# The early projections' product read from the bank, and the attention's rows scaled by ScalarE

## The diff under test

In the early projections (sequences 1 to 3) ScalarE no longer writes the biased half-argument out of the bank beside its tanh. It takes the tanh, then adds one to it in place in SBUF, and VectorE multiplies that with the bank itself, to which it adds the bias in the same instruction. A bank is given back after VectorE's product, not after the tanh. In the attention, the reciprocal of a row's sum stays on VectorE, and the multiplication of the 512 probabilities by it moves to ScalarE. The planner's entries change with both, and so the order that it gives all engines may change.

```diff
@@ free(): whose end gives a bank back
-        return ((("p_th", b, m), "act"),) if b else ((("p_ev", b, m), "dve"),)
+        return ((("p_th", b, m), "dve"),) if b else ((("p_ev", b, m), "dve"),)
@@ plan(): early projections
-                chain(20, ("p_th", b, n), [("act", 1.25), ("dve", 0.7)], (("p_cv", b, n), "pe"),
+                chain(20, ("p_th", b, n), [("act", 1.35), ("dve", 0.7)], (("p_cv", b, n), "pe"),
                       (("p_th", b, n - 1), "act") if n else None)
@@ plan(): attention
             row = chain(60, ("att_row", b, n), [("pe", 0.9), ("dve", 0.7), ("act", 0.8)], row)
-            row = chain(60, ("att_end", b, n), [("dve", 0.9), ("pe", 1.0), ("act", 0.6)], row)
+            row = chain(60, ("att_rec", b, n), [("dve", 0.15), ("act", 0.75)], row)
+            row = chain(60, ("att_end", b, n), [("pe", 0.8), ("act", 0.6)], row)
@@ TensorE, p_mm
                         if banks(b) <= n < UC:
-                            pe.wait_ge(*of("h_th" if b else "h_conv", b, n - banks(b) + 1))
+                            pe.wait_ge(*of("h_u" if b else "h_conv", b, n - banks(b) + 1))
...
                         elif n >= UC:
-                            pe.wait_ge(*of("h_th", b, n - banks(b) + 1))
+                            pe.wait_ge(*of("h_u", b, n - banks(b) + 1))
@@ ScalarE, p_th
                         if b:
-                            act.activation(ucb(b)[:, n, :], ps[:, bank(b, n), :], ACT.Identity, bias=c("conv_bA", n))
                             act.activation(ht[:, n % 2, :], ps[:, bank(b, n), :], ACT.Tanh, bias=c("conv_bA", n))\
+                                .then_inc(s["h_tanh"], 1)
+                            act.wait_ge(s["h_tanh"], UC * (b - 1) + n + 1)
+                            act.activation(ht[:, n % 2, :], ht[:, n % 2, :], ACT.Identity, bias=1.0)\
                                 .then_inc(s["h_th"], 1)
@@ ScalarE, attention
+                    elif t == "att_rec":
+                        act.wait_ge(*of("en_rec", b, n + 1))
+                        act.activation(erow, erow, ACT.Copy, scale=esum[:, n:n + 1]).then_inc(s["en_sc"], 1)
@@ VectorE, p_th
-                        silu("h", b, n, ht[:, n % 2, :], ucb(b)[:, n, :])
+                        if b:
+                            dve.wait_ge(*of("h_th", b, n + 1))
+                            dve.scalar_tensor_tensor(out=ucb(b)[:, n, :], in0=ps[:, bank(b, n), :], scalar=c("conv_bA", n),
+                                                     in1=ht[:, n % 2, :], op0=ALU.add, op1=ALU.mult).then_inc(s["h_u"], 1)
+                        else:
+                            silu("h", b, n, ht[:, n % 2, :], ucb(b)[:, n, :])
@@ VectorE, attention
-                    elif t == "att_end":
+                    elif t == "att_rec":
                         dve.wait_ge(*of("en_exp", b, n + 1))
                         dve.reciprocal(esum[:, n:n + 1], esum[:, n:n + 1]).then_inc(s["en_rec"], 1)
-                        dve.wait_ge(*of("en_rec", b, n + 1))
-                        dve.tensor_scalar(erow, erow, esum[:, n:n + 1], None, ALU.mult).then_inc(s["en_sc"], 1)
```

More of the change, by code:

```diff
@@ L398 @@
     [f"slot{i}" for i in range(NSLOT)] + ["pk_in", "eb_in", "memz", "pm_in", "aneg", "set"] +
-    ["u_out0", "u_out1", "z_out0", "z_out1", "t_out", "u_in", "z_in", "t_in", "diag", "wc",
+    ["u_out0", "u_out1", "z_out0", "z_out1", "t_out", "u_in", "z_in", "t_in", "diag", "wc", "h_tanh",
      "c_mm", "c_up", "c_conv", "c_u", "c_th", "c_tr", "c_tn", "c_bc", "h_zt"] +
```

## The computation

```python
u = silu(causal_conv1d(x @ w_in.T) + conv_b)     # first block, u: 512 tokens x 1024 channels
...
energy = einsum('bnd,bmd->bnm', query, key)      # fifth block, 512 x 512 for each sequence
attention = softmax(energy, axis=-1)
x_m = einsum('bln,bmn->blm', logits, attention)
```

## Where the time went without the edit

| what | value |
|---|---|
| median of three runs | 3143.95 us |
| the profiled execution's own time | 3147.43 us |
| its span in the profile | 3145.6 us |
| TensorE (PE) busy | 2488.8 us, 79% |
| VectorE (DVE) busy | 2437.4 us, 77% |
| ScalarE (ACT) busy | 1243.6 us, 40% |
| GpSimd (POOL) busy | 1061.8 us, 34% |
| granted TensorE clock, mean | 0.864 |
| scans, L1575 | 192, mean 4457 ns |
| chain that ended last | PE 39%, DVE 34%, issue 11%, ACT 9%, POOL 4%, DMA 3% |
| early tanh pass of ScalarE, L1195 | 24, mean 681 ns |
| the attention's exponential on ScalarE, L1391 | 16, mean 682 ns |

### Profiler output for the unedited kernel

The page is one execution under the profiler, slowest core; times in us unless marked ns, Lnnn a source line. Parts: engine busy times, 40 slices in busy tenths (PEclk is TensorE's granted clock), DMA queues, the critical chain, the costliest instruction groups (busy, mean ns, idle before and its releaser), DMA issues.

```text
span 3145.6 us, 20829 instructions
## 1 busy us (share of the span) xinstructions
PE 2488.8 (79%) x6508; PEld 1188.7 (38%) x6508; DVE 2437.4 (77%) x1856; ACT 1243.6 (40%) x1993; POOL 1061.8 (34%) x299
## 2 busy tenths in 40 slices
PE   4787989878959886779698876896887848969965
PEld 1234434323424443334244433342443324445532
DVE  5996898989979988899799889997998893121132
ACT  4333445544253453543534525534345332021222
POOL 1233343444424445424344454243444530000000
PEclk7886999888979998789799887897899869979986
DMA  3124436232213673022127640221265502216920
GB/s 130 35 80 151 135 109 209 80 124 80 60 34 111 201 235 123 25 101 63 37 84 226 222 138 25 87 67 40 90 198 182 164 0 87 71 44 226 294 66 14
DMA packets 160390, 350.11 MB, mean 111 GB/s; under 512 B 30680, under 2 KB 48088, under 8 KB 155608
## 3 DMA queue, kind: packets, MB, share of 16 engines
q1 hardware_dynamic: 134680, 271.89, 27.6%
q10 hardware_dynamic: 20480, 60.10, 5.1%
q0 software_dynamic: 5120, 16.78, 1.6%
HBM read 304.55 MB, written 61.73 MB: 116 GB/s over the span
## 4 chain that ended last, share of the span: by engine, by line
PE 39%; DVE 34%; issue 11%; ACT 9%; POOL 4%; DMA 3%; ACTq 0%; DVEq 0%; SPq 0%; POOLq 0%
DVE hb L1575 12%; PE ps L752 6%; PE ps L944 6%; PE ps L951 5%; DVE hb L1583 4%; DVE hb L1488 4%; PE ps L799 3%; PE ps L806 2%; POOL ya L1859 2%; PE ps L987 2%; PE ps L1078 2%; DMA ring<-in_w_edn 2%; PE ps L874 2%; PE ps L917 2%; DVE sm L1431 1%
## 5 line engine op out<-in xcount | busy, mean ns | idle before, releaser
L1859 POOL TENSOR_TENSOR ya<-ya,hb 128x2048 f32<-128x2048 f32 x188 | 857.2, 4560 | 1364.2 <-DVE hb L1575 1340.1
L1575 DVE TENSOR_TENSOR_SCAN hb<-da,hb 128x2048 f32<-128x2048 f32 x192 | 855.7, 4457 | 1.9 <-ACT da L1118 0.7
L1118 ACT ACTIVATE da<-dl,pk 128x511 f32<-128x511 f32 x768 | 489.0, 710 | 366.2 <-DVE hb L1575 359.2
L1488 DVE TENSOR_TENSOR hb<-du,ps 128x2048 f32<-128x2048 f32 x192 | 436.3, 2272 | 35.4 <-POOL ya L1859 26.2
L1583 DVE TENSOR_TENSOR hb<-hb,ps 128x2048 f32<-128x2048 f32 x192 | 437.7, 2280 | 3.6 <-PE ps L891 2.9
L799 PE MATMUL ps<-V,ring 128*128 128x512 f32 x512 | 243.6, 629 | 24.2 <-DVE V L1516 12.0
L752 PE MATMUL ps<-ring,hid 128*128 128x512 f32 x544 | 247.5, 611 | 4.2 <-DVE hid L1620 3.5
L968 PE MATMUL ps<-ring,hid 128*128 128x352 f32 x480 | 193.4, 486 | 13.1 <-DMA ring<-egu 6.9
L972 PE MATMUL ps<-ring,hid 128*128 128x352 f32 x480 | 189.5, 477 | 13.6 <-ACT X L1358 13.4
L987 PE MATMUL ps<-ring,X 128*128 128x512 f32 x360 | 186.7, 654 | 9.8 <-DMA ring<-in_w_edn 8.4
L944 PE MATMUL ps<-T,ring 128*128 128x512 f32 x352 | 170.7, 630 | 29.2 <-DVE T L1608 19.3
(11 more groups left out here) (270 smaller groups left out, 3446.0 us busy)
## 6 DMA issues: line engine op xcount, KB each, us to landing
ring<-egu SPq DMA_DIRECT2D x240, 352.0 KB, 3.9
ring<-in_w_edn SPq DMA_DIRECT2D x72, 512.0 KB, 5.3
ring<-in_w_fgu SPq DMA_DIRECT2D x44, 512.0 KB, 3.7
hid<-xrows SPq DMA_DIRECT2D x60, 256.0 KB, 4.1
yrows<-X ACTq DMA_DIRECT2D x60, 256.0 KB, 4.5
ring<-wc SPq DMA_DIRECT2D x24, 512.0 KB, 3.9
ring<-in_w_egu SPq DMA_DIRECT2D x24, 512.0 KB, 3.4
ring<-in_w_edn SPq DMA_DIRECT2D x60, 192.0 KB, 4.1
```

Of the source, the lines that this page charges most:

```text
L1118: i = act.activation(dav(n % 2)[:, k, 1:], dl[:, k, 1:], ACT.Exp, scale=Aneg[:, (4 * (u % 3 - 1) if u % 3 else UC) + k, m:m + 1])
L1488: dve.tensor_tensor(hbv(m % NHB), du[:, :, :], wide(ps[:, 5, :], 4), ALU.mult).then_inc(s["dbu"], 1)
L1575: dve.tensor_tensor_scan(hb[:, h, :], da[:, b % 2, :], hb[:, h, :], 0.0, ALU.mult, ALU.add)\
L1859: pool.tensor_tensor(sums, ya[:, :, :], hbv(m % NHB), ALU.add).then_inc(s["acc"], 1)
```

## Measured

About level: a run takes 0.31% less time than it did.

The changed kernel takes 3130.29 us, the median of 16 runs (3122.39 to 3137.96), against 3140.72 us for the kernel before (16 runs, 3132.52 to 3145.16). The ratio is 0.9969, with a 95% interval of 0.9959 to 0.9980: faster by 0.3%, some 10 us, where 34 were forecast. The profiled execution of the changed kernel took 3131.89 us.

A forecast was written before the change was run, and what follows sets the result against it. VectorE's scans, then the last sequence's tail on TensorE, set the end. Early products 31 us plus attention 21 make 52 saved on VectorE; two thirds, 34 us, reach the end, giving 3,110 us, range 3,075 to 3,146.

The forecast's parts named there:

- the order as noise: The static order of all engines is recomputed, which may move some 15 us either way.
- 31 us from the early products: On VectorE, 24 early products would fall from 47.3 to 16.3 us by reading the bank, saving 31 us.
- two thirds of all savings: Of 52 us saved on VectorE, two thirds, 34 us, reach the end, as VectorE awaits tanh and TensorE nears its limit.
- the fuller engine of the scan phase: VectorE is busy 161 to 184 us of each 200 in the scan phase, with TensorE close behind (172 and 179).
- The attention: Its scaling leaves VectorE for ScalarE; three quarters of 27.6 us, or 21 us, count because they lie before the tail.
- The wait itself: VectorE's early products wait for GpSimd additions to end (one lasted 4.03 us); with the bank as operand no such wait.
- The other side: Banks freed only after VectorE's product: 24 waits of half a scan lose 53 us, giving 3,163 us; chance of slower 0.12.

## Review

### Why the prediction was right in direction and wrong in size

**The main cause.** The change carries a gain and a cost. With the engines' old order of tasks kept, the new instructions made the kernel 26.4 us faster (3109.91 against 3136.31 us). The order that the planner computes anew from the changed entries takes 16 of these back: with it the kernel was only 10.4 us faster (3130.29 against 3140.72 us, a ratio of 0.9969). The order alone, with the old instructions, made the kernel 18.8 us slower (3155.11 against 3136.31).

**The step that failed most: the order as noise.** The prediction let the recomputed order move "some 15 us either way" and put its centre at zero. It cost 16 us with the new instructions and 18.8 with the old, both times one way. In the profiles, one of each kernel, ten lie in the tail: from the last scan's end to the end it is 572 to 576 us in the three kernels with the new order and 562 in all four with the old. There the end of the third sequence's fourth block, up to its residual, now comes about and behind the last scan, and the mixing products that TensorE has ahead of the last sequence begin 18.8 us after that scan and not 5.1 us. No run moved the block's end alone. With the new instructions the profiles have another 10.5 in the scan phase (20.5 in all, where 16 were timed; single profiles differ by up to 9 us before the order does). There the new order put other VectorE operations without a PSUM operand beside GpSimd's additions: five groups took 30.5 us longer, of 57.1 that the change saved. How the 10.5 divide between these waits and later arrivals on ScalarE stays open: with GpSimd's addition made to wait for the finishing products (13.0 of the 30.5 us) the kernel took 3126.74 us, a ratio of 0.9959 with an interval (0.9945 to 0.9974) that holds the changed kernel's 0.9969; at one of the three places the trace shows VectorE then waiting 2.81 us for ScalarE's logarithm, and the next product caught in its place.

**The step that was mis-sized: 31 us from the early products.** The prediction took 31 us off the early products and let two thirds of all savings through, some 21 us here. VectorE's time did fall by 29.5 us in that stretch, but with this part alone, in the old order, the kernel gained 5.6 us (3130.67 against 3136.31). The two scan units concerned became only 9.5 us shorter. In the kernel before, TensorE was as busy as VectorE over these 422 us, 376 us each; with the part alone it was busy 190 us of 207 and 181 of 206, and VectorE's wait for the early tanh, which follows TensorE's convolution, rose from 18.2 to 31.3 us. The prediction called VectorE the fuller engine of the scan phase, but its own rows have TensorE ahead of it from 200 to 400 us (172.2 against 160.8); and it then used one factor for both parts, without a working for its size. That TensorE is what held the gain back is read from these waits, as no run changed TensorE's work.

**The attention: near, and in part by luck.** The prediction counted 21 us for three of four sequences' rows, 14 after its factor, and took all rows as caught alike. Alone, in the old order, the scaling on ScalarE gained 18.3 us (3117.98 against 3136.31). Only five of the sixteen multiplications had been caught (3.85 to 4.85 us, where the plain one takes 0.49), all in the scan phase, so 25.7 of the 27.6 us lay there and not 21; that share came out too low where the factor was close.

**The wait itself was read rightly.** VectorE operations that read nothing from PSUM, the memory of the banks that TensorE writes, were held until GpSimd's addition ended: ten of the 24 early products and five of the sixteen scalings of the kernel before lie across such an addition and are longer by 1.9 to 4.4 us, each ending within about its own plain length of the addition's end. With the bank as operand none of the 24 was held (17.8 us in all, 743 ns each, against 47.3), though eleven ran beside such an addition. The Trainium skill, page "SBUF — State Buffer", section "SBUF: two separate sides", says that VectorE and GpSimd share a port pair under an exclusive lock, that the one that starts first has it for its whole instruction, and that VectorE needs it in a two-port mode or, against a GpSimd instruction that reads SBUF, with two SBUF inputs. The trace agrees: in the changed kernel a finishing product that began 0.09 us after GpSimd's addition of 4.52 us took 6.58 us, where its plain length is 2.29, and another that began 0.17 us ahead of its addition took 2.29 us, and the addition 6.50. What the prediction left out is that such a wait depends on where an operation stands, so that other operations with no operand in PSUM can come into it when the order changes.

**The other side.** The prediction's strongest way to a slower kernel, banks given back late at 53 us, did not occur: with the early product alone TensorE waited for such a bank once, for 3.5 us.

### What to carry to other kernels

Where a planner sets the order, a change of instructions is two changes; run the new instructions in the old order and the old ones in the new order before the change is judged. Here that showed a gain of 26 us of which the order takes back 16, and the kernel with the order kept is the faster one. Set each kernel against the runs timed beside it: the medians alone would have made it 20. Count a saving by stretch: 28.0 us off VectorE gave 18.3 us where the attention runs beside the scans, and 29.5 gave 5.6 where TensorE, as full as VectorE, feeds it.

### What the runs showed of the hardware that was not expected

Less than two tenths of a microsecond decide who waits. In the changed kernel three finishing products began 0.01 to 0.09 us behind GpSimd's addition and took 6.58 to 6.67 us; one that began 0.17 us ahead took its plain 2.29 us, and GpSimd's addition took 6.50 in place of 4.5. Closer than that the records don't tell the order: in the kernel before, three scalings began 0.04 us ahead of the addition and were held for all of it (4.83 to 4.85 us), and a finishing product as far ahead was not held (2.29 us, and the addition 6.64). Operations of one SBUF operand are held too, such as the scaling of 128 x 512 (0.49 us plain, 4.85 at most) and a cast of 32 x 512 (416 ns on average before, 1,815 after). The sum of such waits moved about more than it went away: some 51 us were taken from two groups (47.3 less 24 x 0.679, and 27.6 less 16 x 0.49), and 30.5 came back in five others.
